# Split loading of out_w, residual rows in the weights' staging, ternary weights through ACT's queue, and other steps for the weight work, in an attention and BitLinear layer on eight cores

### What does this kernel compute?

```python
def attn(x):                                  # x: 4 x 4096 x 1024, 16 heads of 64
    q, k, v = split(einsum('bse,ehd->bshd', x, qkv_w) + qkv_b)
    probs = softmax(where(causal, q @ k / sqrt(64), large_negative))
    return einsum('bqhd,hde->bqe', probs @ v, out_w) + out_b

def bitlinear(x, w, b):                       # activations to int8 steps, weights to -1, 0, 1
    sx = 127 / max(|x|, over the row);  xq = clip(round(x * sx), -128, 127) / sx
    sw = 1 / mean(|w|);                 wq = clip(round(w * sw), -1, 1) / sw
    return xq @ wq.T + b

x = layernorm(x + attn(x))
h = bitlinear(layernorm(x) * ln1_w + ln1_b, w1, b1)          # 1024 -> 4096
h = layernorm(gelu(h)) * ln2_w + ln2_b
x = layernorm(x + bitlinear(h, w2, b2))                      # 4096 -> 1024
```

### Which lines change?

- `wo` is loaded in three transfers: pairs 0 to 3 into the half that held the V weights, after the last V tile; pairs 4 and 5 into the even K/Q weight slot, after the last Q tile of pair 6; pairs 6 and 7 into the odd slot, after the last Q tile of pair 7. The columns of `wo` are permuted to suit (`wo_off`).
- The residual rows' three buffers lie in the staging buffers of the weights, and their first loads and the addition of the bias wait only for the last weight tile. The rows of the first layer norm's result move to where K and Q lay.
- The ternary weights are loaded on ACT's queue, in step 2 of pair 7, and move as bf16 words of the same bytes.
- The steps with weight work leave out the three ahead of a diagonal step, and the last query block of pair 6.

```diff
 for lo, hi, base in ((1, 3, 0), (3, 7, NW)):
-    free = [g for g in range(NSTEP) if lo <= STEPS[g][0] < hi and not is_diag(g)]
+    free = [g for g in range(NSTEP) if lo <= STEPS[g][0] < hi and not is_diag(min(g + 3, NSTEP - 1))
+            and not is_diag(g) and STEPS[g][:2] != (6, 3)]
...
-    wsp_d = nc.dram_tensor("wspill", [2, 128, EC * HID], F8)
+    wsp_d = nc.dram_tensor("wspill", [2, 128, EC * HID // 2], BF16)
...
-    xr = [at(f"xr{i}", [128, E], F32, o) for i, o in enumerate((rK, rK + 4096, rQ))]
+    xr = [at(f"xr{i}", [128, E], F32, o) for i, o in enumerate((rG, rG + 4096, rG + 8192))]
...
-    x1s = at("x1s", [128, 15 * E], BF16, rG)
+    x1k = at("x1k", [128, 4 * E], BF16, rK)
+    x1q = at("x1q", [128, 2 * E], BF16, rQ)
+    x1s = at("x1s", [128, 9 * E], BF16, rG + 12288)
...
+    def wo_off(p):
+
+        return (4 + p) * E if p < 4 else (p - 4) * E
...
                 e.wait_ge(sem["bg_dve"], NW + j + 2)
                 spill(j)
-
-            e.wait_ge(sem["fl_pe"], AT["Q", 7, 3] + 1)
-            for k in range(4):
-                e.wait_ge(sem[f"d_sp{k}"], 16 * 16)
             e.dma_start(obr[:, :], bass.AP(outb_d, 0, [[0, 128], [1, E]])).then_inc(sem["d_ob"], 16)
-            for k in range(4):
-                e.dma_start(w1s[:, k * 8192:(k + 1) * 8192], wsp_d[0, :, k * 8192:(k + 1) * 8192]).then_inc(sem["d_w1"], 16)
...
-            e.wait_ge(sem["s_pe"], 7 * 80)
             for t in range(3):
                 residual(t)
-            for k in range(4):
-                e.dma_start(w2s[:, k * 8192:(k + 1) * 8192], wsp_d[1, :, k * 8192:(k + 1) * 8192]).then_inc(sem["d_w2"], 16)
             for t in range(3, NTIL):
...
+            def wo_load(first, n):
+                e.dma_start(bass.AP(wo, wo_off(first), [[NP * E, 128], [E, n], [1, E]]),
+                            bass.AP(wo_d, first * 128 * E, [[E, 128], [128 * E, n], [1, E]])).then_inc(sem["d_wo"], 16)
+
             for p in range(2, NP):
                 e.wait_ge(sem["fl_pe"], AT["Q", p - 2, 3] + 1)
                 wkq_load(p)
-
-            e.wait_ge(sem["fl_pe"], AT["Q", 7, 3] + 1)
-            e.dma_start(bass.AP(wo, 0, [[NP * E, 128], [E, NP], [1, E]]),
-                        bass.AP(wo_d, 0, [[E, 128], [128 * E, NP], [1, E]])).then_inc(sem["d_wo"], 16)
+                if p == 6:
+                    e.wait_ge(sem["fl_pe"], AT["V", 1, 31] + 1)
+                    wo_load(0, 4)
+            e.wait_ge(sem["fl_pe"], AT["Q", 6, 3] + 1)
+            wo_load(4, 2)
...
             for t in range(3):
                 out_bias(t)
+
+            e.wait_ge(sem["fl_pe"], AT["Q", 7, 3] + 1)
+            wo_load(6, 2)
...
-                        e.wait_ge(sem["d_wo"], 16)
+                        e.wait_ge(sem["d_wo"], 48)
...
         def _(e):                             # the stream of ScalarE
             for g in range(NSTEP):
                 w = 512 - noff(g)
+                if g == 7 * 80 + 2:
+
+                    e.wait_ge(sem["fl_pe"], AT["Q", 7, 3] + 1)
+                    for k in range(4):
+                        e.wait_ge(sem[f"d_sp{k}"], 16 * 16)
+                    for r, ws, d in ((0, w1s, "d_w1"), (1, w2s, "d_w2")):
+                        for k in range(4):
+                            e.dma_start(ws[:, k * 8192:(k + 1) * 8192].bitcast(BF16),
+                                        wsp_d[r, :, k * 4096:(k + 1) * 4096]).then_inc(sem[d], 16)
```

More of the change, by code:

```diff
@@ L239, in build_program @@
     q1 = at("q1", [128, E], F16, rP + 4096)
-    x1s = at("x1s", [128, 15 * E], BF16, rG)
+    x1k = at("x1k", [128, 4 * E], BF16, rK)
+    x1q = at("x1q", [128, 2 * E], BF16, rQ)
+    x1s = at("x1s", [128, 9 * E], BF16, rG + 12288)
     x1l = at("x1l", [128, E], BF16, rN)
-    obr = at("obr", [128, E], F32, rG + 13 * 2048)
+    obr = at("obr", [128, E], F32, rG + 26624)
     b2r = at("b2r", [128, E], F32, rW)
@@ L267, in x1_ap @@
             return x1l[:, c0:c1]
-        return x1s[:, t * E + c0:t * E + c1]
+        base, first = (x1k, 0) if t < 4 else (x1q, 4) if t < 6 else (x1s, 6)
+        return base[:, (t - first) * E + c0:(t - first) * E + c1]
+    def wo_off(p):
+        return (4 + p) * E if p < 4 else (p - 4) * E
     def v_off(p, kb):
@@ L299, in spill @@
             def spill(j):
-                e.dma_start(wsp_d[j // 32, :, (j % 32) * 1024:(j % 32 + 1) * 1024],
-                            tern[:, (j % 4) * 1024:(j % 4 + 1) * 1024]).then_inc(sem[f"d_sp{j % 4}"], 16)
+                e.dma_start(wsp_d[j // 32, :, (j % 32) * 512:(j % 32 + 1) * 512],
+                            tern[:, (j % 4) * 1024:(j % 4 + 1) * 1024].bitcast(BF16)).then_inc(sem[f"d_sp{j % 4}"], 16)
             e.wait_ge(sem["d_x7"], 16)
@@ L487, in tiles @@
                             i = e.matmul(bank[:, :], attnT[:, p * TOK + a * 128:p * TOK + (a + 1) * 128],
-                                         wo[:, p * E + b * 512:p * E + (b + 1) * 512], start=(p == 0), stop=(p == NP - 1))
+                                         wo[:, wo_off(p) + b * 512:wo_off(p) + (b + 1) * 512], start=(p == 0),
+                                         stop=(p == NP - 1))
                             if p == NP - 1:
```

### What did one profiled run look like?

The page is one execution under the profiler, slowest core; times in us unless marked ns, Lnnn a source line. Parts: engine busy times, 40 slices in busy tenths (PEclk is TensorE's granted clock), DMA queues, the critical chain, the costliest instruction groups (busy, mean ns, idle before and its releaser), DMA issues.

```text
span 1522.4 us, 30327 instructions; the slowest of 8 cores (1509.4 to 1522.4 us)
## 1 busy us (share of the span) xinstructions
PE 1287.0 (85%) x9988; PEld 639.3 (42%) x9988; DVE 960.0 (63%) x1653; ACT 786.3 (52%) x1058; POOL 127.2 (8%) x127
## 2 busy tenths in 40 slices
PE   4899999899999998989478847599888889889896
PEld 1444444444444444545233423244444444344443
DVE  1332266567565566757234545788888888888874
ACT  0245667677587777969435603344443444444441
POOL 3000000000000000000123320000000101010100
PEclk9999999999999999999588978799999999999998
DMA  9912046557244353524841260000000000000000
GB/s 142 160 34 43 15 126 213 154 189 236 69 127 118 120 153 95 184 59 158 225 143 56 71 152 14 1 14 15 15 15 15 14 15 15 29 14 15 14 15 28
DMA packets 45936, 125.27 MB, mean 82 GB/s; under 512 B 4704, under 2 KB 21088, under 8 KB 44128
## 3 DMA queue, kind: packets, MB, share of 16 engines
q1 hardware_dynamic: 34272, 101.84, 20.7%
q0 software_dynamic: 11376, 19.40, 8.4%
q10 hardware_dynamic: 144, 2.10, 0.5%
HBM read 125.94 MB, written 16.78 MB: 94 GB/s over the span
## 4 chain that ended last, share of the span: by engine, by line
PE 53%; DVE 16%; ACT 11%; issue 9%; DMA 7%; POOL 2%; DVEq 1%; ACTq 0%; POOLq 0%; SPq 0%
PE psA L600 14%; ACT ptb L640 9%; PE pf L452 8%; PE pf L462 8%; PE psS L504 7%; PE psS L583 6%; PE psA L523 6%; DVE hp L863 4%; DMA wo_s<-wo 3%; DMA xr<-xq 2%; DVE q L910 2%; PE pf L487 2%; PE pf L565 1%; DMA wv_s<-wv 1%; DVE ptb L806 1%
## 5 line engine op out<-in xcount | busy, mean ns | idle before, releaser
L640 ACT ACTIVATE ptb<-psS 128x1024 bf16<-128x1024 f32 (+7 forms) x640 | 547.4, 875 | 287.3 <-PE psS L504 271.4
L523 PEld LDWEIGHTS psA<-vv,ptb 128*128 128x128 bf16 x4352 | 216.1, 99 | 201.6 <-issue 100.8
L600 PE MATMUL psA<-w2s,q2T 128*128 128x512 fp8e4 x1024 | 257.5, 397 | 44.1 <-ACT q2T L652 44.1
L523 PE MATMUL psA<-vv,ptb 128*128 128x65 bf16 x4352 | 244.7, 196 | 51.4 <-DVE ptb L806 44.7
L452 PE MATMUL pf<-xT,wkq_s 128*128 128x512 bf16 x768 | 240.6, 394 | 25.4 <-DMA xT<-xt 18.1
L583 PE MATMUL psS<-w1s,q1T 128*128 128x512 fp8e4 x1024 | 232.2, 386 | 15.7 <-ACT q1T L652 15.7
L504 PE MATMUL psS<-qT,kT 64*128 64x512 bf16 (+7 forms) x1280 | 231.7, 357 | 15.7 <-ACT ptb L640 12.0
L667 ACT ACTIVATE gt<-hp 128x1024 bf16<-128x1024 f32 x64 | 67.6, 1057 | 187.1 <-DVE hp L863 187.1
L600 PEld LDWEIGHTS psA<-w2s,q2T 128*128 128x128 bf16 x1024 | 97.9, 101 | 152.3 <-issue 68.2
L583 PEld LDWEIGHTS psS<-w1s,q1T 128*128 128x128 bf16 x1024 | 99.9, 99 | 136.4 <-issue 26.4
L462 PE MATMUL pf<-wv_s,xT 128*128 128x512 bf16 x512 | 141.7, 396 | 6.4 <-DVE vv L746 3.6
(11 more groups left out here) (83 smaller groups left out, 975.1 us busy)
## 6 DMA issues: line engine op xcount, KB each, us to landing
stage<-w1t SPq DMA_DIRECT2D x64, 512.0 KB, 4.8
stage<-w2t SPq DMA_DIRECT2D x64, 512.0 KB, 4.7
xT<-xt POOLq DMA_DIRECT2D x8, 1024.0 KB, 41.0
wspill<-tern SPq DMA_DIRECT2D x64, 128.0 KB, 2.0
xr<-xq SPq DMA_DIRECT2D x16, 512.0 KB, 3.8
out<-xr SPq DMA_DIRECT2D x16, 512.0 KB, 2.6
wkq_s<-wkq POOLq DMA_DIRECT2D x8, 512.0 KB, 5.7
w1s<-wspill SPq DMA_DIRECT2D x4, 1024.0 KB, 16.0
```

What stands on the lines that cost most here:

```text
L523: i = e.matmul(psA[:, h * 512 + c * 65:h * 512 + (c + 1) * 65], ptb[:, po:po + 128], vv[:, vo + 65 * h:vo + 65 * (h + 1)], start=(kb == 0 ...
L600: r = e.matmul(psA[:, nn * 512:(nn + 1) * 512], q2T[:, cc * 128:(cc + 1) * 128], w2s[:, cc * E + nn * 512:cc * E + (nn + 1) * 512], start= ...
L640: e.activation(bass.AP(ptb, (g % 3) * 1024 + noff(g), [[3 * 1024, 128], [512, 2], [1, w]]), bass.AP(psS[g % 2], noff(g), [[1024, 128], [51 ...
```

### What were the times without the change?

| | |
|---|---|
| time, median of 3 runs | 1524.76 us (1524.56 to 1526.6) |
| the profiled execution's own time | 1523.99 us |
| its span on the slowest core | 1522.4 us (cores 1509.4 to 1522.4) |
| PE busy | 1287.0 us (85%) |
| DVE busy | 960.0 us (63%) |
| ACT busy | 786.3 us (52%) |
| chain that ended last | PE 53%, DVE 16%, ACT 11%, issue 9%, DMA 7% |
| of it the load of out_w | 3% |

### What happened to the run time?

The edit hardly moved the run time (-0.38%).

| | before | after |
|---|---|---|
| time, median | 1524.76 us | 1519.21 us |
| ratio, 95% interval | | 0.9962 (0.995 to 0.9973) |
| profiled execution: time; span of the slowest core | 1523.99; 1522.4 us | 1520.69; 1519.1 us |
| its cores: mean; spread | 1516.6; 13.0 us | 1511.2; 22.6 us |
| PE, DVE, ACT busy | 1287.0, 960.0, 786.3 us | 1288.3, 959.8, 786.4 us |

The kernel is 5.5 us faster; 1501 us was forecast, and the time lies above the stated range.

The account below looks back on a forecast made before the run. The prediction took TensorE to be held by out_w's single load at the start of the last head pair, and by masks. Terms 20 + 7 - 3 = 24 us gave 1501 us, between 1484 and 1518; faster 0.88.

Parts of the forecast that it names:

- the denser weight work and the transfers issued from ACT together: Weight work in fewer steps and eight transfers issued between ACT's exponentials: plus 3 us, estimated without a row of its own.
- the early load of out_w: Out_w's parts loaded before the last head pair: given no cost; only the part left to issue at the end was considered.
- TensorE's waits for masks: 44.7 us in 52 waits: a third put at stake from weight tiles ahead of masks on VectorE, half recovered, minus 7 us.
- The stall for out_w: Start of the last head pair: TensorE's 20.9 us wait for one 38.45 us load goes, minus 18 to 21 us.
- no other wait would simply take its place: Start of the last head pair: residual rows come early, no longer behind the ternary weights, so the next wait should not replace out_w's.
- the way to 1535 us: Slower case, 0.06: dense weight work starves, 4.5 us of waits for staged tiles grow past 35 us in VectorE's stream.

### Why was the prediction wrong?

**The main cause.** The change wins 19 us at the end of attention and gives 13 back ahead of it, most of it because its choice of steps packs the weight work. In the mean of the eight cores of one execution, the start of the last head pair became 16.8 us shorter and pair 6 2.3 us, but pairs 1 to 5 together 12.6 us longer, so that 24 us forecast became 5.5. With the new choice of steps alone, in the kernel before, the time rose by 0.5%, and pairs 1, 2 and 5 became 3.9, 2.3 and 2.7 us longer. With everything of the change but that choice, pairs 1 to 6 were as before, each within 0.7 us.

Three steps of the prediction failed. It allowed 3 us for the denser weight work and the transfers issued from ACT together: the last query blocks of pairs 1, 2 and 5 alone became 9.4 us longer, and the issues took 4.2. It put the early load of out_w at nothing: pair 4 became 4.3 us longer. And it expected 7 us back from TensorE's waits for masks, which in sum are as long as before.

**The stall for out_w: right.** The prediction took the 20.9 us that TensorE waited for one 38 us transfer as the gain, and held that no other wait would simply take its place. The wait is gone (21.1 us on core 2, 21.3 in the mean of the cores), and the last part of out_w lands in 6.4 us. That the weight work leaves pair 6's last query block belongs to this gain: with all the old steps the residual rows came later, out_w's last part went out behind them and behind the ternary weights, and the start of pair 7 won 10.6 us instead of 16.8.

**Sending the ternary weights off from ACT: known, but without a number.** Eight issues between two exponentials held ACT (ScalarE) for 4.7 us, and that step grew from 0.95 to 5.19 us in the mean of the cores. The prediction gave this and the denser weight work 3 us together, as an estimate without a row. The issues alone took 4.2 us and turn the 21 us into 16.8. This is read from the trace; no run leaves them out.

**The masks: right in kind, too large, and paid for elsewhere.** The step that failed was that a third of the 44.7 us which TensorE waited for masks came from weight tiles ahead of them, and that half of that, 7 us, would come back. In the mean of the cores the wait was 44.1 us before and 44.2 after. Where the schedule before had weight work right ahead of the masks, something came back: in the second query block of pairs 1 and 2, where two tiles stood there, the block took 18.3 instead of 19.3 us, with the new choice of steps alone as well; the second blocks of pairs 3 to 6 add 1.8 us to that, 3.8 us in all. But of the waits on core 2, 43.3 us, 16.2 lie in the last pair, which has no weight work, and the ternary pass used every third step of stretches of 8, 16 and 24, which leaves the step right ahead of the first mask free anyway. And what the dense steps could not finish came in front of the masks of the last blocks, where the wait rose by 1.6 and 1.5 us in pairs 1 and 2. That more tiles close to the masks can be dear was seen with 64 tiles spread over 168 steps: there pair 3 became 5.6 us and pair 4 3.7 us longer. Not every block with a tile in the step ahead of a mask grew, though, so the place of that one tile is not all of it.

**The denser weight work: mechanism named, size missed.** The prediction had it as the way to 1535 us: four staging buffers, about 6 us from one use to the next, a tile each 1.5 us at best, and 1.45 us wanted. That average was right on the edge, and the stretches are not average: in the last block of pairs 1 and 2, 17 tiles fall into 20 steps of 1.16 us, in runs of four and five. There DVE (VectorE) waited for staged tiles (on core 2 15.6 us in the pass for 4.2 before), and what it did late came in front of the masks that it should have kept free of: on core 2 the first mask of the last block in pair 1 came 4.9 us after its diagonal steps began, before it was 2.4 us. In pair 5 it isn't the transfer but DVE itself: no core waited for a staged tile there. Ternary tiles one behind the other start 2.25 us apart on core 2, two steps took 1.9 us, and with ten tiles in 24 steps DVE was busy for 23.27 of 26.70 us and the stretch 3.7 us longer on that core. In pair 3, where 24 steps take 28.4 us, the same ten tiles cost the block 0.2 us; in the third block of pairs 5 and 6, with six tiles in 16 steps, they cost nothing. So the sum to be made was the weight work and the drains (copies of the projections out of the accumulators) of a whole stretch against that stretch's length, pair by pair and block by block.

**Out_w's early part: left out.** The prediction priced only the transfer that is left for the end. The first, 2 MB as it lies in memory, went out in pair 4 among staged tiles that came in every second step; on core 2 one of them took 12.30 us to land instead of 5, DVE stood still for 5.11 us with drains behind it, and in the mean of the cores pair 4 grew by 4.3 us. With that transfer later the pair was 0.7 us longer than before. With it early but the tiles in every third step it was 0.3 us: it takes both.

**How small gaps became microseconds.** In pairs 1, 2, 4 and 5 together, TensorE was at half its clock for 35.9 us per core, before for 13.4. On core 2, its waits of 1.9, 3.3 and 6.0 us for masks ended at 276.0, 375.1 and 536.3 us, and the granted clock was 1.2 instead of 2.4 GHz from 276 to 280, from 375 to 379 and from 532 to 543 us. The Trainium skill, TensorE: Matmul & The Clock Gate, section A second HAM failure mode: psum-queue depth-cycling, tells of another kernel in which short idle stretches between groups of matmuls make the clock go back and forth; the trace agrees as far as these stretches go. How much of the 12.6 us is the gaps and how much the clock, no run here tells apart.

The best combination that was run, the change with out_w's early parts after the weight work and the old steps in pairs 1 and 2, took 0.9912 (0.9882 to 0.9941) of the time before, from two executions: by these values more than twice the gain, with pair 5 still 2.1 us long.

Two smaller things are settled by the traces. Pair 6 owes its 2.3 us to its first two query blocks (10.7 to 9.8 and 18.5 to 17.4 us); its last block, from which the weight work was taken, took 29.8 us for 29.9. And the cores of the changed kernel do not spread clearly more than before: 18.8 us in the mean of 11 executions, 17.4 in that of 16 of the kernel before.

What stays open: why the first query block of pair 4 is 1.5 us longer, with out_w's transfer late too; why pairs 1 and 2 kept 1.4 and 1.3 us in the best combination, and 0.3 and 0.1 with the same steps in another run; and whether more than the place of single tiles made pairs 3 and 4 long when 64 tiles were spread over 168 steps.

### What carries over to other kernels?

When background work is moved out of the way of something, count what it is moved into: its time in a whole stretch against the length of that stretch, in the densest one and not on average, and also the time that its staging buffers need to come round. A wait that looks as if background work caused it is only worth a term of the sum as far as the schedule shows the background work right ahead of it; write the pattern out first, and leave out the waits where there is no background work. A load that was taken off the critical path still shares the DMA engines with whatever it now runs beside.

### What did the hardware show beyond that?

- Eight transfers of 1 MB issued from ACT took 5.4 us of its stream (0.35 us for the first, 0.6 to 0.9 us each for the others on average), and for 4.68 us of them no exponential ran.
- On core 2 of the kernel before, the first three residual rows (512 KB each), issued behind 4 MB of ternary weights in the same queue and beside out_w's load, took 22.0 to 28.9 us to land. In the changed kernel they go out 34 us ahead of the ternary weights and land in 5.7 to 7.3 us. No run has them beside those weights in another queue.
- The last 512 KB part of out_w landed in 6.4 us when it was issued 4.8 us ahead of the ternary weights, and in 15.4 us when it was issued behind them, though these went through another queue (ACT's; out_w goes through GpSimd's).
